# Window sums walked by key position, packed constants, and the norms' inverse root as one power operation on GpSimd, in an eight-core audio tower kernel

**Trace summary.** The page is one execution under the profiler, slowest core; times in us unless marked ns, Lnnn a source line. Parts: engine busy times, 40 slices in busy tenths (PEclk is TensorE's granted clock), DMA queues, the critical chain, the costliest instruction groups (busy, mean ns, idle before and its releaser), DMA issues.

```text
span 204.7 us, 4281 instructions; the slowest of 8 cores (202.3 to 204.7 us)
## 1 busy us (share of the span) xinstructions
PE 185.3 (91%) x1801; PEld 94.9 (46%) x1801; DVE 134.5 (66%) x251; ACT 114.6 (56%) x166; POOL 32.1 (16%) x30
## 2 busy tenths in 40 slices
PE   5596788898999999999999999999999998999940
PEld 2393677463454443544343445455354453543510
DVE  4578296489789569946698146737538239891392
ACT  2264345435747686358886237658675085855620
POOL 2099170000000000000000000005005005280130
PEclk9889655999999999999999999999999999999995
DMA  5977000000000000000000000000000100010011
GB/s 132 257 124 275 6 0 5 3 3 5 2 0 6 5 0 0 5 0 3 5 0 0 2 6 0 3 3 0 0 6 2 25 0 3 0 25 0 3 25 25
DMA packets 6634, 4.94 MB, mean 24 GB/s; under 512 B 4952, under 2 KB 5976, under 8 KB 6616
## 3 DMA queue, kind: packets, MB, share of 16 engines
q1 hardware_dynamic: 6184, 4.26, 8.2%
q10 hardware_dynamic: 432, 0.41, 0.7%
HBM read 4.04 MB, written 0.51 MB: 22 GB/s over the span
## 4 chain that ended last, share of the span: by engine, by line
PE 70%; DVE 12%; ACT 7%; DMA 4%; issue 3%; SPq 1%; ACTq 0%; DVEq 0%
PE psum L997 13%; PE psum L922 12%; PE psum L933 11%; PE psum L985 10%; DMA const<-in_const 4%; ACT prob L401 4%; PE psum L1036 4%; PE psum L1021 3%; PE psum L945 3%; PE psum L897 3%; PE psum L961 2%; DVE pick L618 2%; PE psum L1075 2%; ACT g L488 2%; DVE yw L705 2%
## 5 line engine op out<-in xcount | busy, mean ns | idle before, releaser
L730 DVE TENSOR_REDUCE mx<-psum 128x4 f32<-128x992 f32 x32 | 36.5, 1183 | 5.9 <-PE psum L961 5.7
L401 ACT ACTIVATE prob<-psum 124x992 f32<-124x992 f32 x32 | 30.6, 998 | 7.3 <-PE psum L933 7.1
L385 ACT ACTIVATE hid<-psum 128x992 f32<-128x992 f32 x32 | 30.8, 999 | 3.3 <-PE psum L922 3.1
L933 PE MATMUL psum<-g,nst 64*124 64x496 f32 x128 | 30.9, 593 | 0.6 <-ACT g L488 0.3
L361 POOL TENSOR_TENSOR yw<-yw 124x512 f32<-124x512 f32 x6 | 7.7, 1277 | 149.3 <-DVE yw L705 149.2
L922 PE MATMUL psum<-n2st,w1g 64*128 64x496 f32 x128 | 30.8, 593 | 0.0
L985 PE MATMUL psum<-hid,w 128*64 128x496 f32 x128 | 28.8, 584 | 0.0
L997 PE MATMUL psum<-prob,nn 124*64 124x496 f32 x128 | 28.7, 582 | 0.0
L394 ACT ACTIVATE yt<-psum,biases 128x496 f32<-128x496 f32 x16 | 10.3, 672 | 19.3 <-PE psum L985 19.3
L409 ACT ACTIVATE ut<-psum 128x496 f32<-128x496 f32 x16 | 9.2, 583 | 18.7 <-PE psum L997 18.6
L705 DVE TENSOR_TENSOR yw<-psum,comb 124x1024 f32<-124x1024 f32 x8 | 9.8, 1224 | 13.7 <-PE psum L897 13.6
(11 more groups left out here) (120 smaller groups left out, 234.2 us busy)
## 6 DMA issues: line engine op xcount, KB each, us to landing
const<-in_const SPq DMA_DIRECT2D x1, 524.0 KB, 8.7
w1g<-in_experts SPq DMA_DIRECT2D x1, 516.0 KB, 7.2
hid<-in_last SPq DMA_DIRECT2D x1, 516.0 KB, 9.3
xin<-in_x SPq DMA_DIRECT2D x1, 512.0 KB, 10.2
w<-in_W2T SPq DMA_DIRECT2D x1, 512.0 KB, 6.3
out<-xt SPq DMA_DIRECT2D x8, 62.0 KB
prob<-in_maps SPq DMA_DIRECT2D x1, 384.0 KB, 6.3
xt<-in_xT SPq DMA_DIRECT2D x1, 256.0 KB, 7.3
```

The costliest lines, as they stand in the source:

```text
L385: nc.scalar.activation(hid[:, e, :, :], banks_of(f"l1_{e}", p)[:, :, 0:PAIR], ACT.Relu).then_inc(drained[f"l1_{e}"], 1)
L401: nc.scalar.activation(prob[0:HALF, prob_slot(p, i), :].rearrange("p (k n) -> p k n", k=2), banks_of(f"s{i}", p)[0:HALF, :, 0:PAIR], ACT.E ...
L730: V.tensor_reduce(to[:, :, :, b], banks_of(f"mx{i}", p)[:, :, 0:PAIR].rearrange("p r (k s) -> p r k s", k=2), AX.X, ALU.max).then_inc(drai ...
L933: last = mm(banks_of(f"s{i}", p)[0:HALF, par, 0:PAIR], nst[rows, p % 2, b, tt, 0:HALF], g[rows, p % 2, four, :, b * TOKENS:(b + 1) * TOKEN ...
```

**Timings so far.**

| | us |
|---|---|
| median of 3 runs | 207.41 (207.19 to 208.19) |
| the profiled execution, its own time | 206.64 |
| its span on the slowest core (core 4) | 204.7 |
| spans of the eight cores | 202.3 to 204.7 |
| TensorE matmul busy | 185.3 (91%) |
| VectorE busy | 134.5 (66%) |
| ScalarE busy | 114.6 (56%) |
| GpSimd busy | 32.1 (16%) |
| chain that ended last | TensorE 70%, VectorE 12%, ScalarE 7%, DMA 4%, issue 3% |

**Task.**

```python
# x: (64, 256, 64). WIN = 9, windows n_w = 248, heads 8, experts 8 of width 256, top 2
key = einsum('nwsc,cu->nwsu', x_win, W_key)              # x_win: 9 rows from each start
qry = einsum('nwc,cu->nwu', x_ctr, W_qry)                # the window's middle row
score = einsum('nwsu,u->nws', tanh(qry[:, :, None, :] + key + b), v)
h = einsum('nwsc,nws->nwc', x_win, softmax(score, axis=2))
# attention over 248 tokens, 8 heads of width 64, on a layer norm of h without gain
q, k, val = (layernorm(h) @ W for W in (WQ, WK, WV))
h = h + softmax(q k^T / sqrt(8)) val @ Wout + bout
# top-2 mixture of experts on a layer norm of h
n = layernorm(h);  g = n @ Wg.T + bg
h = h + sum over e of combine[e] * (relu(n @ W1[e].T + b1[e]) @ W2[e].T + b2[e])
```

**Change tried.**

- The sums are stored by key position. A line r of tanh holds, for each key position congruent to r, its nine windows, so that window_scores reads 63 adjacent columns at a time: 36 matmuls for a pair instead of 68. On GpSimd a pair's sums are nine instructions of one line each. For pair 0 the matmuls wait for each third of the tanh by itself.
- The sums of pair 1 move from GpSimd to VectorE.
- v is placed into vplace on the chip (a zeroed tile and two small copies) and no longer loaded as 288 columns. The constants of zeros and ones are packed as bf16; the identity and the centring matrix are loaded ahead or apart; x and the output are laid out on the host so that a partition's part is contiguous, with one output store for a pair instead of two.
- The table for the inverses, pick, is spread by ScalarE, later, instead of by VectorE at the start.
- A norm's inverse root is one tensor_tensor with ALU.pow (exponent -0.5) on GpSimd, between VectorE's reduction and its scaling. The eight VectorE instructions go.
- Three of four warming groups (1 + 2 + 2 matmuls) become one of 4. The order of steps on every engine and the bank table are written anew.

```diff
-SUMS_ON_DVE = (0,)
+SUMS_ON_DVE = (0, 1)
...
-for _name, _width in (("tmap", 2 * C), ("ident", 128), ("band", 256), ("spread", 512), ("lower", 64), ("rankmax", 8),
-                      ("pick", 16), ("centre", C)):
+for _name, _width in (("tmap", 2 * C), ("ident", 128), ("centre", C), ("spread", 256), ("band", 128), ("lower", 64),
+                      ("rankmax", 8), ("pick", 16)):
...
+LEAD = WIN - 1
+SPAN = TOKENS // WIN + 2
+SKEWED = LEAD + WIN * SPAN
+KQ = LENGTH + 12
...
-            key = kq[:, slot, 0, WIN - 1 - rows.start:WIN - rows.start]
-            query = kq[:, slot, 1, WIN // 2:WIN // 2 + 1]
-            return engine.tensor_tensor(tanh[:, slot, rows, :], steps_of(query, [0, n], [1, PADDED]),
-                                        steps_of(key, [-1, n], [1, PADDED]), ALU.add)
+            lines = kq[:, :, :, :].rearrange("p slot k l -> p (slot k l)")
+            at = 2 * KQ * (p % 2) + rows.start
+            key = lines[:, at:at + 1]
+            query = lines[:, at + KQ + WIN // 2 - LEAD:at + KQ + WIN // 2 - LEAD + 1]
+            to = tanh[:, p % 2, rows.start, rows.start:rows.start + 1]
+            return engine.tensor_tensor(steps_of(to, [SKEWED + 1, n], [WIN, SPAN], [1, WIN]),
+                                        steps_of(query, [1, n], [WIN, SPAN], [1, WIN]),
+                                        steps_of(key, [1, n], [WIN, SPAN], [0, WIN]), ALU.add)
...
+            def root(p, norm):
+
+                pool.wait_ge(averaged[norm], p + 1)
+                nc.gpsimd.tensor_tensor(stat[:, norm, 1, :], stat[:, norm, 0, :], power[:, :], ALU.pow
+                                        ).then_inc(rooted[norm], 1)
...
-                query_plus_key(nc.gpsimd, p, slice(0, WIN)).then_inc(pool_summed, 1)
-
-            sums(1); sums(2); sums(3); expert_sum(0, 0); expert_sum(0, 1); expert_sum(1, 0); expert_sum(1, 1)
-            expert_sum(2, 0); expert_sum(2, 1)
+                for line in range(WIN):
+                    last = query_plus_key(nc.gpsimd, p, slice(line, line + 1))
+                last.then_inc(pool_summed, 1)
+
+            sums(2); root(0, 0); root(1, 0); sums(3); root(2, 0); root(0, 1); root(3, 0); root(1, 1); root(2, 1)
+            expert_sum(0, 0); expert_sum(0, 1); root(3, 1); expert_sum(1, 0); expert_sum(1, 1); expert_sum(2, 0)
+            expert_sum(2, 1)
...
-                link(V.tensor_reduce(s[:, 0, :], sqr[:, norm], AX.X, ALU.add))
-                mark(V.tensor_scalar(s[:, 1, :].bitcast(I32), s[:, 0, :].bitcast(I32), -0.5, float(RSQRT_GUESS),
-                                     ALU.mult, ALU.add), "variance", norm, p)
+                V.tensor_reduce(stat[:, norm, 0, :], sqr[:, norm], AX.X, ALU.add).then_inc(averaged[norm], 1)
...
-                after("variance", norm, p)
-                v, y, t = stat[:, norm, 0, :], stat[:, norm, 1, :], stat[:, norm, 2, :]
-                link(V.tensor_tensor(t, y, y, ALU.mult))
-                link(V.tensor_tensor(t, t, v, ALU.mult))
-                link(V.scalar_tensor_tensor(y, t, -RSQRT_ROOT, y, ALU.add, ALU.mult))
-                link(V.tensor_tensor(t, y, y, ALU.mult))
-                link(V.tensor_tensor(t, t, v, ALU.mult))
-                link(V.scalar_tensor_tensor(t, t, -HALLEY_ROOT, t, ALU.add, ALU.mult))
-                link(V.scalar_tensor_tensor(y, t, HALLEY_REST, y, ALU.add, ALU.mult))
+                dve.wait_ge(rooted[norm], p + 1)
+                y = stat[:, norm, 1, :]
...
-                hold(pe, tanh_done, p + PARTS)
                 for r in range(WIN):
-                    for lo, hi, row in ((0, r + 1, WIN - 1 - r), (r + 1, WIN, 0)):
-                        for qt in range(4 if lo < hi else 0):
-                            at = QUARTER * qt + lo
-                            of = steps_of(tanh[:, p % 2, row, at:at + 1], [WIN, QUARTER // WIN], [PADDED + 1, hi - lo])
-                            to = bank_of("sc", p)[32 * qt:32 * qt + 32, 0:QUARTER].rearrange("p (a e) -> p a e", e=WIN)
-                            last = mm(to[:, :, lo:hi], vplace[:, r, :], of, start=(r == 0 and lo == 0),
-                                      stop=(r == WIN - 1))
+                    hold(pe, tanh_done, p + PARTS if p else r // PART + 1)
+                    for qt in range(4):
+                        at = LEAD + QUARTER * qt
+                        last = mm(bank_of("sc", p)[32 * qt:32 * qt + 32, 0:QUARTER], vplace[:, r, :],
+                                  tanh[:, p % 2, r, at:at + QUARTER], start=(r == 0), stop=(r == WIN - 1))
...
-            keep_warm(1, 1); window_rows(0); keys_queries(3); keep_warm(2, 2); window_scores(1); window_weights(0)
-            window_rows(1); window_spread(0); set_up_products(); window_sum(0); window_weights(1); h_rows(0)
-            window_spread(1); window_scores(2); window_sum(1); window_rows(2); h_rows(1); norm1_cols(0)
-            keep_warm(3, 2); gram(0, 0); gram(0, 1); norm1_cols(1); row_max(0, 1); row_max(0, 0); row_max(0, 2)
+            keys_queries(3); window_rows(0); keep_warm(1, 4); window_scores(1); window_weights(0); window_rows(1)
+            window_spread(0); set_up_products(); window_sum(0); window_weights(1); h_rows(0); window_spread(1)
+            window_scores(2); window_sum(1); window_rows(2); norm1_cols(0); h_rows(1); gram(0, 0); gram(0, 1)
```

More of the change, by code:

```diff
@@ L153, in audio_tower @@
         ht = sb("ht", [128, 3, TOKENS])
-        stat = sb("stat", [HALF, 2, 3, 4])
+        power = sb("power", [HALF, 4])
+        stat = sb("stat", [HALF, 2, 2, 4])
         sqr = sb("sqr", [HALF, 2, 4, C + 1])
@@ L265, in audio_tower @@
         squared = [sem("squared1"), sem("squared2")]
+        averaged = [sem("averaged1"), sem("averaged2")]
+        rooted = [sem("rooted1"), sem("rooted2")]
         gate_shifted = sem("gate_shifted")
@@ L336, in store @@
                     sp.wait_ge(last_summed, 1)
-                for b in range(2):
-                    sp.dma_start(out_v[p, b], res[:, p, 2 * b:2 * b + 2, :]).then_inc(out_stored, 16)
+                sp.dma_start(io["out"][p], res[:, p]).then_inc(out_stored, 16)
             maxima(0, 0); maxima(0, 1); maxima(1, 0); denominators(0); maxima(1, 1); maxima(2, 0); denominators(1)
-            maxima(2, 1); maxima(3, 0); denominators(2); maxima(3, 1); denominators(3); store(0); store(1); store(2)
+            maxima(2, 1); denominators(2); maxima(3, 0); maxima(3, 1); denominators(3); store(0); store(1); store(2)
             store(3)
-            sp.wait_ge(out_stored, 2 * 16 * PAIRS)
+            sp.wait_ge(out_stored, 16 * PAIRS)
         @block.gpsimd
@@ L347, in _ @@
             steps = [0]
-            for t in (kq[:, :, :, LENGTH:264], sn[:, :, :, :], wt[:, :], mx[:, :, :, :]):
+            for t in (kq[:, :, :, LENGTH:], vplace[:, :, :], sn[:, :, :, :], wt[:, :], mx[:, :, :, :]):
                 nc.gpsimd.memset(t, 0.0)
@@ L506, in window_tanh @@
                     hold(act, dve_summed, part + 1)
-                of = tanh[:, p % 2, rows, :].rearrange("p r w -> p (r w)")
+                of = tanh[:, p % 2, rows, LEAD:LEAD + PADDED]
                 nc.scalar.activation(of, of, ACT.Tanh, bias=tok[:, 1:2]).then_inc(tanh_done, 1)
@@ L529, in set_up_products, with set_up_pick @@
                                      [:, :, 0, :], ACT.Copy).then_inc(products_started, 1)
+            def set_up_pick():
+                act.wait_ge(const_loaded, 16)
+                of = cst("pick").rearrange("p (k par o) -> p k par o", par=2, o=1)
+                nc.scalar.activation(pick[:, :, :].rearrange("p k (par c) -> p k par c", par=2),
+                                     of.broadcast_to([128, 8, 2, C]), ACT.Copy).then_inc(pick_ready, 1)
             act.dma_start(kq_w[:, :, :].rearrange("p k u -> p (k u)"), io["W_kq"]).then_inc(kq_loaded, 16)
@@ L564, in _ @@
+            expert_out(3, 1); expert_out(3, 2); expert_out(3, 3)
         @block.vector
@@ L584, in _ @@
             V.memset(warm[:, :], 0.0)
+            V.memset(power[:, :], -0.5)
             V.memset(kv_map[:, :, :, :], 0.0)
             V.memset(nn[:, :, :, :], 0.0)
-            V.memset(sqr[:, :, :, C:C + 1], EPS / HALLEY_SCALE ** 2)
+            V.memset(sqr[:, :, :, C:C + 1], EPS)
             link(V.memset(n2[:, :, :], 0.0))
@@ L610, in set_up @@
                 dve.wait_ge(tok_loaded, 16)
-                V.tensor_scalar(vplace, vplace, tok[:, 0:1], None,
-                                ALU.mult).then_inc(v_placed, 1)
-            def set_up_pick():
-                dve.wait_ge(const_loaded, 16)
-                of = cst("pick").rearrange("p (k par o) -> p k par o", par=2, o=1)
-                V.tensor_copy(pick[:, :, :].rearrange("p k (par c) -> p k par c", par=2),
-                              of.broadcast_to([128, 8, 2, C]))
+                for b in range(2):
+                    at = slice(C * b, C * b + C)
+                    last = V.tensor_copy(steps_of(vplace[at, 0, WIN * b:WIN * b + 1], [33, WIN]),
```

(45 more changed lines are left out.)

162 lines of the change are left out of this document (71 added, 91 removed), and 60 rows, old and new, of the table PE_ORDER.

**Estimate beforehand.** It took TensorE, saturated from 60 to 100 us, and the latency-bound window stage ahead as the bound. Terms 3 + 1 + 0.5 + 1.5 + 0.5 = 6.5 us, taken as 6 off 207.4, gave 201.4 us, range 198 to 205.5.

**After the run.** New time over old: 0.9444, so faster.

The changed kernel takes 196.07 us (median of 5 runs, 195.60 to 196.58) against 207.41 us before: a ratio of 0.9444 with a 95% interval of 0.9416 to 0.9473, or 10.9 to 12.1 us less. The forecast was 201.4 us in a range of 198 to 205.5 us: the direction was right, the gain nearly twice as large.

What follows compares the result with a forecast made beforehand.

Steps and rivals of the forecast that it cites:

- TensorE is saturated behind the window stage: From 60 to 100 us TensorE is busy 39.82 of 40 us, so an earlier start of that stretch is kept.
- The new order of steps: Across the engines: the new order must fit the 6.5 us sum, so only 6 us were taken off.
- The root: At the norms: seven steps removed, 1.4 us a norm, against two handovers and a GpSimd power; counted zero on the path.
- The score matmuls: In window_scores on TensorE: half as many matmuls over the same columns save 0.3 to 0.8 us a pair, 1.5 in sum.
- GpSimd's long sums stretch VectorE's steps: In the window stage: two VectorE steps are stretched by GpSimd; cutting the sums takes some 3 us off at 26 us.
- A VectorE step waits for one of the short GpSimd instructions at most: In the window stage: with sums as nine instructions, a VectorE step waits for at most one, about 0.5 us.
- Some of the clock may return: In the window stage, where the clock was 0.50: shorter waits may bring part of it back, counted as 0.5 us.
- Pair 1's sums on VectorE: At VectorE's start, replacing pick: about 2.9 us instead of 4.64 on GpSimd; pair 1 ready some 2 us earlier, 1 counted.
- loads and stores: At the kernel's loads and output: smaller loads and one last store instead of two give about 0.5 us.
- The way to a slower kernel: At first and last norm: slow or queued power, 2 us more each, poorer TensorE order; 209 us, chance of slower 0.05.

**Why the prediction was right in direction and wrong in size.**

The forecast was 6 us less; the kernel took 11.3 us less, 207.41 to 196.07 us. The main cause is the window stage, and in it the lead, the stretch from the end of pair 0's score matmuls to the first attention matmul (the gram of pair 0): 13.8 us on every core, where the kernel before took 20.5 to 23.3 us. The rest of the kernel took 163.8 us on each core against 165.8 us. The lead by its parts, from the two traces:

| us | before, slowest core | before, median | after, all cores |
|---|---|---|---|
| end of pair 0's scores to end of pair 1's | 7.8 | 6.0 | 3.9 |
| to pair 1's softmax weights, ready on VectorE | 6.9 | 6.7 | 4.0 |
| to the end of pair 2's scores | 5.8 | 5.6 | 3.4 |
| to the first gram matmul | 2.7 | 2.7 | 2.5 |

Two things went: the long and broken runs of short score matmuls, and the stretched VectorE scaling ahead of pair 1's weights. The new orders of steps keep other waits from taking their place, and with them falls of the clock. The parts don't add up one by one. Measured by taking one thing out of the changed kernel, the storage by key position is worth 7.3 us, the root on GpSimd 6.3 us and the new orders 4.5 us, which is more than the whole gain. With all new operations but the old orders the kernel took 200.63 us (0.9662).

- **TensorE is saturated behind the window stage, so what starts it earlier is kept.** Right. In the changed kernel, with and without its warming matmuls (matmuls that compute nothing and fill a wait), every core took 163.7 to 163.9 us from the first gram matmul on, whether that began at 26.5 or at 33.0 us. The 2.0 us gained behind it can be followed on cores whose clock held: 165.8 to 165.9 us before, 165.2 to 165.6 us with the storage by key position, 164.4 to 164.5 us with the root on GpSimd besides, 163.7 to 163.9 us with all.
- **The new order of steps, counted as 0.5 us lost.** This step failed: the orders were worth 4.5 us (3.5 to 5.5 us). They were in the diff, but the sum priced only operations. With the old orders 3.1 us come back in the lead and 1.1 us behind it. 2.1 us of the lead are one wait, on all eight cores: ScalarE's old order has pair 3's tanh (2.19 us) ahead of its copy of pair 2's scores, and TensorE stands still for the copy. In the kernel before, pair 2's scores ended only after that tanh, so the order cost nothing; as soon as the scores are fast it costs 2.1 us. The 1.1 us behind are the clock, which falls after this wait and makes the first eight recorded gram matmuls take 2.7 to 3.7 us and not 1.94 us. The trace shows the wait; no kernel with this one step moved was run, and the other 1.0 us in the lead isn't put down to single steps.
- **The root, counted as zero on the path.** Failed in the new orders. With the eight VectorE steps put back into the changed kernel it took 201.72 us, 6.3 us more by the ratios, and TensorE waited 4.5 us for normalised rows instead of 0.3 us. At most 0.75 us of this comes from pair 3's sums, which move on GpSimd by that edit. In the old orders adding the root gave 0.8 us, within the intervals, and 1.1 us behind the first gram in the traces. The reading is that the old orders leave TensorE other work behind a norm and the new ones don't; the new orders without the root were run, the old ones with all else and without it were not.
- **The score matmuls, half as many over the same columns, save 1.5 us.** This step failed in its size. The mechanism was right, the size was off by more than three: a pair's matmuls took 1.20 us and not 2.52 us, 1.3 us a pair and 5.3 us in all. 136 recorded matmuls in 2.52 us are 18.5 ns each, 72 in 1.20 us are 16.7 ns each: the time goes by their number, not by their columns. The slowest core before also had 3.0 us of TensorE's idle time inside the scores, in two stalls put down to issue (1.2 to 2.1 us on the other seven). They were in view, but not in the sum; they are absent wherever the sums are stored by key position. With that storage taken out of the changed kernel they are back (2.5 us in two stalls), though the clock stayed at 1.00 from 20 to 40 us, and it took 202.78 us, 7.3 us more.
- **GpSimd's long sums stretch VectorE's steps; 3 us on the chain at 26 us.** Right: pair 1's weights came 2.7 us sooner after its scores in the median (6.7 us to 4.0 us). On seven of eight cores before, TensorE waited 2.9 us for them, on the slowest only 0.6 us, since it was still at work at half clock. But the reason in the changed kernel is that no GpSimd sum runs beside that scaling any more. Where nine short instructions do, in the kernel with the old orders, the scaling and the two steps behind it took 1.5 us, against 4.0 to 4.3 us beside one long instruction and 0.7 us beside none.
- **A VectorE step waits for one of the short GpSimd instructions at most.** Mostly so, and not always: on two of eight cores of the kernel with key-position storage, warming and the root in the old orders, the scaling was held 2.65 and 2.67 us, to the end of all nine, and the clock fell behind it. With one long instruction a pair put back into the changed kernel, that kernel lost 4.4 us (199.52 us), but on the six cores whose clock held it lost 0.6 us ahead of the first gram and won 0.6 us behind it. So in the profiled execution the loss lies with the two cores on which the clock fell.
- **Some of the clock may return, 0.5 us.** Too small for what the clock can cost. Before, the clock was 0.50 from 24 to 36 us on the slowest core, and below 1.00 in 30 to 35 us on all eight; what this cost there can't be told, as TensorE was partly waiting anyway. In the kernel with key-position storage alone it cost 2 to 3 us at the first gram. With the four warming matmuls taken out of the changed kernel the lead was 17.3 us on one core of eight and 15.0 us on another, against 13.7 to 13.8 us on the six whose clock held, and the first of them set the time (198.64 us).
- **Pair 1's sums on VectorE (1 us), loads and stores (0.5 us).** Near enough, as far as the runs show; the two were not run apart. Together with pick on ScalarE they are what lies between the kernel with key-position storage, warming and root (0.9786) and the one with all operations (0.9662): 2.6 us, 1 to 4 us by the intervals. Between these two the stretch from the end of pair 0's scores to the end of pair 1's shrank from 5.4 to 4.3 us in the median. From the end of the last matmul to the end of the span there were 6.9 us before and 6.2 us after, so the single store is worth at most 0.7 us.
- **The way to a slower kernel: the power takes several us, or queues behind GpSimd's sums, 209 us.** It didn't come: the power took 1.01 us each time, and VectorE waited 0.54 us for the first. The two delays of 2 us that this rival names would give 205.4 us; the 3.6 us up to 209 us had no number behind them.

Why VectorE's steps are held at all agrees with the Trainium skill, "SBUF — State Buffer", section "Who interferes with whom": by it, a VectorE instruction with two SBUF inputs contends with a GpSimd instruction that reads SBUF, and one with at most one SBUF input outside the two-port modes doesn't. The trace before agrees. Under the GpSimd sum of 25.05 to 29.69 us the scaling with both inputs in SBUF took 3.54 us, while the band weighting, with one input in PSUM, took 0.69 us as ever:

```profile
25.15 0.69 DVE L766 TENSOR_TENSOR band<-psum,const 128x512 f32<-128x512 f32 x1 [0.28 <-PE psum L1066]
```

**What to carry to other kernels.**

Before a latency-bound stage that feeds a saturated engine, look at the start of the saturated part on every core: one number, and the rest of the kernel is a constant. When a diff rewrites the order of steps beside its operations, price the order as a term of its own, positive or negative. An operation made faster arrives at its neighbours earlier, so look at what stands ahead of the next step on each engine: here a copy behind a tanh took back 2.1 us that was free before. A step taken off a busy engine may be worth little in the old order (0.8 us here) and several us in another (6.3 us). For short matmuls count instructions and not columns, put every idle time of the trace into the sum, those named issue too, and ask of each wait ahead of a busy stretch whether the clock falls behind it on one of the cores. To compare kernels, measure between two events of the same core: first grams differed by up to 2 us among the cores of the changed kernel, the lead by 0.01 us.

**What the runs showed of the hardware.**

- Short matmuls in four column groups of 32: 18.5 ns per recorded matmul at 7 to 56 columns, 16.7 ns at 63 columns, at clock 1.00. The Trainium skill, "TensorE: Matmul & The Clock Gate", section "Wait — 56ns, not 53.3ns?", has a floor of about 25 ns from start to start however small the matmul. That the number of matmuls, and not their columns, sets the time agrees. The spacing of the records is lower than that floor, and the measurement decides for records; for each of the 68 or 36 matmuls that the program writes, with two records each, it is 37 and 33 ns, above it.
- A power of 124x4 elements on GpSimd took 1.01 us each time (1007 to 1021 ns), with VectorE free meanwhile; the eight VectorE steps from guess to root took 1.55 us back to back (33.56 to 35.11 us), and 2.9 us beside GpSimd's expert sums.
- Nine GpSimd instructions of 128x261 took 5.51 us, one of 128x2349 took 4.41 us: the split costs GpSimd 1.1 us a pair.
- Beside nine short GpSimd instructions a 63x72 VectorE scaling took 0.23 to 0.47 us and the two steps behind it 1.2 us together (0.49 us with nothing beside them); but on two cores of one kernel the scaling took 2.65 and 2.67 us, to the end of the nine.
- Among cores of one execution the clock fell on some and not on others, with the same program: for long on one of eight without the warming matmuls, on two of eight with the long GpSimd sum. The lead was 3.5 to 3.8 us longer there than on the cores whose clock held.
